# Reordering the set-up stage of a two-level modulated-convolution kernel: where the turn filter, the exponent table and the second sample's first layer stand

**Trace summary.** How to read it: one execution, slowest core, us unless ns; L and a number is a source line. 1 busy time by engine, 2 the same in 40 slices (tenths; PEclk the granted TensorE clock), 3 DMA queues, 4 the chain that set the end, 5 groups by cost and what they waited for, 6 DMA issues and landing times.

```text
span 932.0 us, 14652 instructions
## 1 busy us (share of the span) xinstructions
PE 918.5 (99%) x5032; PEld 826.8 (89%) x5032; DVE 494.2 (53%) x1071; ACT 410.0 (44%) x764; POOL 92.1 (10%) x115
## 2 busy tenths in 40 slices
PE   7899999999999999999999999999999999999998
PEld 6789899899899898898898898988998899998998
DVE  6795345245245244254344365587566556666555
ACT  4863333343244144233234234486555565555540
POOL 0000000000000000000000020321211121111121
PEclk9999999999999999999999999999999999999999
DMA  8802101101101011011012011334222221122111
GB/s 288 268 1 69 46 23 68 45 23 68 30 37 68 23 45 68 23 45 68 23 45 68 23 57 46 63 96 131 69 68 91 90 90 68 68 73 86 68 68 69
DMA packets 33004, 64.29 MB, mean 69 GB/s; under 512 B 11728, under 2 KB 13776, under 8 KB 32976
## 3 DMA queue, kind: packets, MB, share of 16 engines
q1 hardware_dynamic: 23904, 30.90, 11.1%
q0 software_dynamic: 9072, 33.03, 9.5%
HBM read 47.14 MB, written 16.78 MB: 69 GB/s over the span
## 4 chain that ended last, share of the span: by engine, by line
PE 92%; DVE 4%; ACT 2%; issue 1%; DMA 0%; DVEq 0%; ACTq 0%
PE conv_ps L180 9%; PE conv_ps L182 9%; PE conv_ps L181 9%; PE fold_ps L776 6%; PE prod_ps L966 5%; PE prod_ps L967 5%; PE prod_ps L968 5%; PE prod_ps L933 5%; PE prod_ps L935 5%; PE prod_ps L934 5%; PE prod_ps L1042 4%; PE prod_ps L1041 4%; PE fold_ps L741 3%; PE turn_ps L887 3%; PE turn_ps L935 2%; PE turn_ps L933 2%
## 5 line engine op out<-in xcount | busy, mean ns | idle before, releaser
L166 DVE TENSOR_TENSOR h_lo<-conv_ps,h_hi 64x512 fp32r<-64x512 f32 x128 | 88.3, 689 | 47.2 <-ACT h_hi L840 46.1
L180 PE MATMUL conv_ps<-h_hi,e_hi 128*128 128x512 f32 x256 | 104.1, 407 | 3.0 <-ACT e_hi L791 2.5
L181 PE MATMUL conv_ps<-h_lo,e_hi 128*128 128x512 f32 x256 | 102.6, 401 | 0.0
L182 PE MATMUL conv_ps<-h_hi,e_lo 128*128 128x512 f32 x256 | 102.4, 400 | 0.0
L860 ACT ACTIVATE cond<-conv_ps,bias,demod_tab 128x510 f32<-128x510 f32 x64 | 49.8, 778 | 105.7 <-PE conv_ps L182 103.1
L966 PE MATMUL prod_ps<-b_hi,xt 128*128 128x512 f32 x240 | 93.5, 390 | 0.0
L967 PE MATMUL prod_ps<-b_lo,xt 128*128 128x512 f32 x240 | 93.4, 389 | 0.0
L968 PE MATMUL prod_ps<-b_hi,xt 128*128 128x512 f32 x240 | 93.4, 389 | 0.0
L933 PE MATMUL prod_ps<-a_hi,xt 128*128 128x384 f32 x240 | 81.1, 338 | 0.0
L935 PE MATMUL prod_ps<-a_hi,xt 128*128 128x384 f32 x240 | 81.1, 338 | 0.0
L934 PE MATMUL prod_ps<-a_lo,xt 128*128 128x384 f32 x240 | 81.0, 338 | 0.0
(11 more groups left out here) (299 smaller groups left out, 2162.8 us busy)
## 6 DMA issues: line engine op xcount, KB each, us to landing
x_in<-in_x SPq DMA_DIRECT2D x64, 128.0 KB, 2.7
res<-in_x POOLq DMA_DIRECT2D x16, 512.0 KB, 3.5
x_after_first<-res POOLq DMA_DIRECT2D x16, 512.0 KB, 2.9
x_in<-x_after_first SPq DMA_DIRECT2D x64, 128.0 KB, 2.7
res<-x_after_first POOLq DMA_DIRECT2D x16, 512.0 KB, 3.6
out_x<-res POOLq DMA_DIRECT2D x15, 512.0 KB, 3.0
a_raw<-in_adapter_in SPq DMA_DIRECT2D x8, 544.0 KB, 8.4
b_raw<-in_adapter_out SPq DMA_DIRECT2D x8, 512.0 KB, 8.2
```

The lines of the kernel that those rows point to most:

```text
L166: return nc.vector.tensor_tensor(out, whole, hi.bitcast(F32), ALU.subtract)
L180: nc.tensor.matmul(out, hi(w), moving_hi(i), start=(i == 0), stop=False)
L181: nc.tensor.matmul(out, hi(w), moving_lo(i), start=False, stop=False)
L182: last = nc.tensor.matmul(out, lo(w), moving_hi(i), start=False, stop=(i == n - 1))
```

**Starting point.**

| What | Value |
|---|---|
| median of three runs | 933.09 us (931.63 to 933.41) |
| the profiled execution's own time | 933.7 us |
| span of its profile | 932.0 us |
| TensorE matmul busy | 918.5 us, 99% |
| VectorE / ScalarE / GpSimd busy | 494.2 / 410.0 / 92.1 us |
| granted TensorE clock, mean | 0.996 |
| waits of TensorE from 58 us to the end, all | 1.8 us |

**Task.**

```
x = x + L0_ffn(L0_cond(x, style))       # adapters: 64 experts of rank 16, gated by a top-16 softmax
x = x + L1_ffn(L1_cond(x, style))       # int4 weights, dequantized, plus bias

def cond(x, style):                     # x is (32 samples, 64 channels, 1024)
    for i, typ in enumerate(('same', 'upsample', 'same', 'downsample')):
        s = style @ mod_w[i].T + mod_b[i]                 # one scale per sample and channel
        weight = SCALE * w[i] * s[:, None, :, None]       # 3 taps
        weight = weight * rsqrt(sum(weight * weight) + EPS)
        x = conv(x, weight) + biases[i]                   # transposed conv, then blur, for 'upsample'
    return x                                              # blur, then stride-2 conv, for 'downsample'
```

**Patch.** Three lists of the head are reordered; the operations stay the same. On TensorE the turn filter's blur and the second sample's layer 1 go behind fold 3, around fold 2, and the second inner sum comes ahead of the composite's first use. On ScalarE the fold input stands directly behind the split of x, the load of the exponent table and the scaling of the turn filter come behind fold 3, the layer-1 output of the second sample comes behind fold 2, the split of pair 1 comes after the first conditioned output, and one chunk of the adapter weights moves to a later call. On VectorE the bias table, the second inner sum and the first adapter chunk are earlier.

```diff
@@ block.tensor
             head_blur(pe, set0, "f2")
-            head_blur(pe, set0, "turn")
-            head_edge_tensor(pe, set0, 0)
             pe_layer1(pe, 0, 0, buf0, True)
             pe_fold3(pe, 0, buf0, True)
+            head_edge_tensor(pe, set0, 0)
+            inner_tensor(pe, 0, set0, 0)
+            head_blur(pe, set0, "turn")
+            pe_fold2(pe, 0, buf0, True)
+            head_edge_tensor(pe, set0, 1)
+            inner_tensor(pe, 0, set0, 1)
             pe_layer1(pe, 0, 1, buf0, True)
-            head_edge_tensor(pe, set0, 1)
-            pe_fold2(pe, 0, buf0, True)
-            inner_tensor(pe, 0, set0, 0)
             pe_cond(pe, 0, 0, buf0)
-            inner_tensor(pe, 0, set0, 1)
             head_edge_tensor(pe, set0, 2)
             pe_cond(pe, 0, 1, buf0)
@@ block.scalar
             act_split(act, 0, 1, buf0, True)
-            head_turn(act, set0)
-            nc.scalar.preload_act_table(ACT.Exp)
             act_fold_start(act, 0, buf0, True)
             act.wait_ge(S.tables_ready, 1)
             act_layer1(act, 0, 0, buf0)
             act_fold3(act, 0, buf0, True)
             act.wait_ge(S.sides_cleared, 1)
             head_wide(act, set0)
-            act_layer1(act, 0, 1, buf0)
+            nc.scalar.preload_act_table(ACT.Exp)
+            head_turn(act, set0)
             act_a(act, 0, 1)
             act_fold2(act, 0, buf0, True)
-            act_a(act, 1, 3)
-            split(1, buf0)
+            act_layer1(act, 0, 1, buf0)
+            act_a(act, 1, 2)
             act.wait_ge(S.bias4_ready, 1)
             act_cond(act, 0, 0, buf0)
-            act_a(act, 3, 4)
+            split(1, buf0)
+            act_a(act, 2, 3)
             act_fold_start(act, 1, buf0)
             act_cond(act, 0, 1, buf0)
-            act_a(act, 4, 5)
+            act_a(act, 3, 4)
@@ first_step(i, first): if first
-                    act_a(act, 5, 6)
+                    act_a(act, 4, 5)
                     act_turn(act, i, buf0)
                     act_layer1(act, c, 0, conv)
-                    act_a(act, 6, KT)
+                    act_a(act, 5, KT)
                     act_fold3(act, c, conv)
@@ block.vector
             dve_split(v, 0, 1, buf0, True)
+            bias_vector(v, 0, set0)
             head_lo(v, set0)
             head_edge_vector(v, set0, 1)
             dve_fold3(v, 0, buf0)
-            bias_vector(v, 0, set0)
             dve_layer1(v, 0, 0, buf0)
             inner_vector(v, 0, set0, 0)
             dve_fold2(v, 0, buf0)
+            inner_vector(v, 0, set0, 1)
             head_edge_vector(v, set0, 2)
             dve_layer1(v, 0, 1, buf0)
-            inner_vector(v, 0, set0, 1)
             head_edge_vector(v, set0, 3)
             split(1, buf0)
+            dve_a(v, 0, 1)
             head_edge_vector(v, set0, 4)
             dve_fold_start(v, 1, buf0)
-            dve_a(v, 0, 1)
```

**Predicted.** TensorE was taken as the bound. Composite 2.8 us earlier, slow matmuls 1.6, less a new 0.5 wait, with small terms: 4.4 us lead; less 0.5 at fold 2 of pair 1: 3.9, giving 929.2 us, range 927.7 to 931.2.

**Effect.** The edit hardly moved the run time (-0.48%).

The changed kernel takes 927.65 us (926.98 to 929.1), the kernel before beside it 932.43 us (931.32 to 933.47): a ratio of 0.9952, 95% interval 0.9939 to 0.9964, or 4.8 us less.

The account below looks back on a forecast made before the run.

Parts of the forecast that it names:

- Time saved in the head reaches the end: From 58 us to the end TensorE waits only 1.8 us, so time saved in the head arrives nearly whole.
- The early fold input frees fold 3, and filling brings the composite forward: Head: fold input near 13.45 us, fold 3 near 14.75, composite first used near 24.4 instead of 27.17, 2.8 us earlier.
- The slow matmuls behind the second wait go with it: After the composite's first use, about eight matmuls at 0.63 us return to 0.39, saving 1.6 us.
- A wait of 1.1 us at fold 3, with layer 1 at 1.5 us and a blur that costs 3.34 us wherever it stands: TensorE before fold 3: the first sample's layer 1 ends near 13.6 us, leaving about 1.1 us idle; blur priced at 3.34.
- A new wait of 0.5 us before the second sample's use of the composite: TensorE in the head: the second sample's composite has its low part later, costing about 0.5 us.
- One more adapter chunk behind the turn takes back 0.5 us at fold 2 of pair 1: ScalarE splits one more chunk (1.1 us) behind the turn, delaying fold 2 of pair 1 by about 0.5 us.
- The forecast's way to end slower: Head: the 1.1 us wait and later blur spread slow matmuls over 8 us, losing 6.6, to 935.8 us; slower: chance 0.04.

**Why the prediction was right in the outcome, and where it was not.**

The main cause: the new order took two waits of TensorE, 1.26 us before fold 3 and 2.54 us before the composite's first use, out of the head (3.80 us), and with the second wait went the fall of the clock behind it (1.72 us). The blur became 1.23 us shorter and layer 1 of the first sample 1.16 longer, and the rest 0.94 longer. In all the head is 4.65 us shorter, and the kernel went from 932.43 to 927.65 us. The forecast was 929.2 from 933.09, a gain of 3.9 (range 927.7 to 931.2). The median of 927.65 lies just below that range, beside a kernel before that read 932.43; the ratio of 0.9952 on 933.09 gives 928.6, and measured again the changed kernel took 929.13. Of the gain that the forecast left out, about 0.5 us is a loss that did not come (the adapter chunk below), and 0.2 us a larger lead of the head.

- **Time saved in the head reaches the end.** Held. After 58 us TensorE waited 1.8 us in all before the change. The lead was 4.57 us at pair 1's first layer and 4.58 at the turn of pair 0's gated values; with the clock's late fall in both profiles, the spans differ by 4.5 (932.0 against 927.5).
- **The early fold input frees fold 3, and filling brings the composite forward.** Held: fold 3 starts at 15.08 (14.75 forecast), the composite is used at 24.37 (24.4 forecast). Both are needed. With only the fold input written earlier, the head of the old kernel shrank by 1.5 us (the median fell by 2.7, from 934.27 to 931.61) and the wait for the composite stayed at 2.26. With the blur put back ahead of layer 1 in the new kernel, the ratio to the kernel before rose from 0.9955 to 0.9980, and in the trace pair 1 started 0.95 us later; with the second sample's layer 1 put back behind fold 3, a wait of 1.06 us returned.
- **The slow matmuls behind the second wait go with it.** Held: 1.6 forecast, 1.72 in the trace. Ten useless matmuls in that wait, with nothing else changed, kept the granted clock at 1.00 from 28 to 33 us instead of 0.66 and gave 1.53 us by themselves. The fall does not come in every execution: in three of 17 of the old kernel the mean clock was 1.000, and their times were still 4.1 to 4.7 us above those of the changed kernel at the same mean, so where no fall came the old kernel lost about as much in a way that no profile shows. The rows show the two levels as 512 columns in 0.425 us (the 1.2 GHz level) and in 0.233 (the 2.4 GHz level). The Trainium skill, in "TensorE: Matmul & The Clock Gate", section "What's actually happening", says that the throttled level is the default and activity releases it; the trace agrees, as the matmuls fell to 0.63 us behind the idle time and stayed at 0.39 once it was filled.
- **A wait of 1.1 us at fold 3, with layer 1 at 1.5 us and a blur that costs 3.34 us wherever it stands.** Failed. The forecast priced each matmul at the pace of its old place: layer 1, which had stood behind the blur, at full speed, and the blur at its slow 3.34 us. In the profile of the changed kernel all early matmuls ran at the lower level until about 15.5: layer 1 took 2.86 us and filled the wait, and the blur, moved behind that point, took 2.11. The longer layer 1 took the place of the wait. Fold 3 started 0.33 us later than forecast, as the scales for its input came 0.34 us later in this execution (13.74 against 13.40). That the composite was nevertheless used within 0.03 us of the forecast is luck: the blur was 1.23 us shorter than priced and the steps around it 0.65 longer, and the rows of the kernel before add up to 24.6 and not to 24.4. In a second profile of the changed kernel the clock rose by 13.6, layer 1 was short, and a wait of 0.73 stood there instead, with fold 3 0.13 us away: either way the fold input sets the time.
- **A new wait of 0.5 us before the second sample's use of the composite.** Right in kind, about 0.3 in size: the use starts at 28.09, and edge layer 2, which began at 27.16, takes some 0.6.
- **One more adapter chunk behind the turn takes back 0.5 us at fold 2 of pair 1.** Failed: nothing came back. Fold 2 waits 0.25 us there, as before (0.26).

Why the chunk costs nothing is in the order of VectorE and ScalarE. VectorE's timeline before:

```profile
43.36 3.70 DVE L166 TENSOR_TENSOR a_lo<-a_raw,a_hi 128x1088 fp32r<-128x1088 f32 x3
47.09 0.88 DVE L760 SCALAR_TENSOR_TENSOR r_lo<-fold_ps,scale,r_hi 128x256 fp32r<-128x256 f32 x2
```

VectorE's timeline after:

```profile
38.78 3.70 DVE L166 TENSOR_TENSOR a_lo<-a_raw,a_hi 128x1088 fp32r<-128x1088 f32 x3
42.51 0.88 DVE L760 SCALAR_TENSOR_TENSOR r_lo<-fold_ps,scale,r_hi 128x256 fp32r<-128x256 f32 x2
```

ScalarE's timeline after:

```profile
37.35 3.12 ACT L1134 ACTIVATE a_hi<-a_raw 128x1088 fp32r<-128x1088 f32 x3
40.49 0.84 ACT L755 ACTIVATE r_hi<-fold_ps,scale 128x256 fp32r<-128x256 f32 x2
```

After the change ScalarE has fold 3's high part done at 41.33, but VectorE is busy with three chunks until 42.48. VectorE set the time of fold 2 before and after, and VectorE had moved with the rest by 4.58 us (42.51 against 47.09).

The forecast's way to end slower, a lower clock for longer, did not come with the change, but it is near. With the 1.28 us table load put back ahead of the fold input, a wait of 1.09 us stood at fold 3, TensorE stayed at the lower level until about 19.7 us, and the head grew by 2.6 us, 1.4 of it from slower matmuls. That is one profile, of an execution of 930.27 us; two others of that kernel took about 928.5, so it is not shown that the wait brings the longer slow stretch each time.

**What to carry to other kernels.**

A wait of the engine that sets the time is best ended from both sides: bring what it waits for forward on the engine that writes it, and put independent work of the waiting engine into what is left; the early write alone gave 1.5 of 4.65 us here. Price a moved matmul by the pace it will have in its new place: in a head that starts slow the same blur cost 3.34 or 2.11 us, and in one profile a wait of 1.09 us there went with a loss of 2.6 us. Before a later chunk on one engine is charged to the path, see which engine's result the waiting one takes last.

**What was not expected of the hardware.**

In the profile of the changed kernel the granted clock reads 1.00 from 12 to 16 us while layer 1's matmuls follow each other at 0.425 us for 512 columns, the 1.2 GHz level; behind the second wait of the kernel before, the same pace read 0.66 for its stretch. At the start of this kernel the pace of like matmuls showed the level, and the printed clock did not.

The moment when that first slow stretch ends moved between executions of the same kernel: by 13.6 us in one profile of the change, near 15.5 in the other.

The switch of the exponent table cost no more than its load. In the changed kernel with the load put back ahead of the fold input, it stands directly between two activations, and ScalarE's rows were:

```profile
12.87 0.71 ACT L811 ACTIVATE x_hi<-x_in,style_tab 128x513 fp32r<-128x513 f32 x1
13.60 1.28 ACT L1497 ACT_TABLE_LOAD   x1
14.89 0.80 ACT L722 ACTIVATE v_hi<-down_T,scale 128x192 fp32r<-128x192 f32 x2
```

The activation behind it starts 0.01 us after the load's end, the load 0.02 after the activation ahead of it: 1.3 us in all. The Trainium skill, in "ScalarE: Activation LUTs", section "What ACT_TABLE_LOAD costs", gives about 1283 ns for the load, which agrees, and about 1380 ns more for a drain, which these rows do not show; the measurement decides.
